# A six-phase kernel: a quarter of the state-space products move from VectorE to GpSimd, and one square of the matrix-memory phase is issued a unit later

## The chip, the cores and the metric

The kernel runs on one core of a Trainium2 chip. Its time is the device time of one execution in microseconds (us). The engines are named as in the profile: PE (TensorE), DVE (VectorE), ACT (ScalarE), POOL (GpSimd), SP (SyncE, which issues the DMAs here).

## The reference, cut to what matters

Eight layers are added one after the other to x, which has 4 x 1024 tokens of 128 channels. The change touches two of them: the state-space layer (`_L1_attn_a_ref`) and the matrix-memory layer (`_L1_attn_b_ref`).

```python
# state space: I = 256 channels, N = 16 states, 1024 tokens, 4 batches
conv = silu(sum(conv_w[k] * xp[:, k:k+T] for k in range(4)) + conv_b)
xpj = conv @ xproj_w
ts, Bm, Cm = xpj[..., :64], xpj[..., 64:80], xpj[..., 80:96]
delta = softplus(ts @ dt_w + dt_b)
def step(state, inp):
    h_t, d_t, g_t, B_t, C_t = inp
    new = exp(A * d_t[:, :, None]) * state + d_t[:, :, None] * B_t[:, None, :] * h_t[:, :, None]
    y = einsum('bin,bn->bi', new, C_t) + D * h_t
    return (new, y * g_t)
out = ssm @ out_w + out_b
...
# matrix memory: h from 8 heads of 16 channels
mu = mean(h, axis=-1); var = var(h, axis=-1)
h_norm = (h - mu) / sqrt(var + 1e-6) * outnorm_w
```

## The kernel before, in words

**The phases.** Eight phases run one after the other (`ORDER`). Each engine runs a program of its own, written by hand, and waits on semaphores; nothing reorders the instructions afterwards. The state-space phase is the fifth, the matrix-memory phase the seventh.

**State-space phase.** The sequence of 4 batches is cut into 8 halves of W = 512 tokens (`c` is 0 to 7; an odd half carries on the states of the even half before it, through `last`). A half has 16 turns, one for each state n; a turn has two units, one for each block of 128 channels. For a unit u:

- ACT writes exp(delta x A) into a PSUM bank (L1716, `s_da`);
- POOL multiplies `du` by a row of B that a DMA has broadcast over the partitions (L1624, `dbu`, `s_dbu`);
- DVE runs the recurrence over the 512 tokens (L1537, a scan, into `st`, `s_scan`), keeps the last column in even halves (L1546), and multiplies the states by C (L1552, from `st` and the PSUM bank CBANK into `sc`, `s_mult`);
- PE has put row n of C, broadcast over the partitions, in CBANK (L1793, `s_bc`), which is one bank, so it waits until the products of the turn before are done; and it adds `sc` to YBANK over the 16 turns with an identity matmul (L1801, "the sums", `s_acc`).

`st` and `sc` are rings of 4 units, `dbu` one of 6. `ssm_order` writes each engine's turns: at turn q it calls `front` for a turn ahead (POOL 2 turns ahead, ACT and PE 1), `back` for turn q, and the pieces of the preparation for the next half whose turn `SSM_AT` gives. POOL's pieces come ahead of `front`, those of the other engines behind `back`.

**The preparation** of half c+1 lies in the turns of half c. On PE: `h` (L1770) at turn 15 of the half before, the convolutions `c0` and `c1` (L1775) at turns 1 and 2, `g` at 3, `ts` (L1780) at 6, `bc` (L1784) at 7, `dt` (L1786) at 8. On ACT: the silu with two table loads at 6, `dt` (L1693, L1694) at 9, `exp` at 10, `ln` and `mid` (L1702, L1706) at 11. On POOL: `rest` (L1587) at 9, `low` (L1594) and `sum` (L1599) at 12, `delta` (L1606) at 13, `du` (L1611) at 14. Even halves 0, 2 and 4 also prepare a layer norm (`stats`, `pow`, `rms`, `xn`), in which DVE's `rms1` at turn 7 waits for POOL's `pow1`, and that for ACT's `xn0`; halves 2, 4 and 6 have PE's output product (`result`, L1752) at turn 10.

**The end of a half.** In turn 0 of the next half, behind its two scans, DVE's `finish` (L1529) reads YBANK and adds D x h. It waits for `s_acc` of all 32 units of the half that ended.

**SP** (`ssm_sync`) stores the 16 rows of B of a half in DRAM and reads them back, 2 rows at a time, broadcast to 128 partitions.

**Matrix-memory phase.** 8 chunks of 4 units (b = 0 to 3). `ml_order` calls on each engine, unit by unit: `weights` and `scores` of the unit ahead, `mid` and `back` of this unit, and a `post` piece of the chunk before. On DVE, `post` piece 0 is a chain of six instructions up to `hc` (L2007), and piece 1 starts with a sum over `sq` (L2012). ACT computes `sq`, the square of `hc`, in piece 0 (L2160). ACT's `weights` are the exponentials of the unit ahead (L2145), `mid` is the copy `oT` (L2155). DVE's `mid` is `um` (L1951). PE's `scores` (L2255) write four banks; for the second pair of them they wait for the `oT` and the `um` of the unit before.

## Time and profile before

| what | us |
| --- | --- |
| three runs: median, lowest, highest | 2409.56, 2404.99, 2412.84 |
| the profiled execution: its own time | 2401.92 |
| its span | 2400.2 |
| busy in the span: PE, DVE, ACT, POOL | 1961.5, 1622.4, 1261.8, 1193.0 |
| mean granted TensorE clock | 0.905 of full speed |

The profile is of one execution, whose own time is 7.64 us below the median of the three runs. A busy share is an average over eight phases that have different limits, so it tells nothing of what a change in one of them is worth: that is read from the order of time within the phase. In a timeline row the first number is the start, the second the length of the group, and the brackets at the end say how long the engine was idle ahead of it and what it then waited for. The order in time on one engine is that of its program.

### The profile page before, as it was taken

To read this page: it belongs to the slowest core of one execution; us is meant where nothing else is said; L and a number is where in the kernel's file an instruction comes from. 1 tells how busy PE (TensorE), PEld (TensorE's weight loads), DVE (VectorE), ACT (ScalarE), POOL (GpSimd) and SP (SyncE) were. 2 spreads that over 40 slices of the span, in tenths; PEclk is the share of its full clock that TensorE was granted. 3 is DMA by queue.
4 is the path that set the end of the run, shared out by engine and by line. 5 is a ranking of instruction groups with operands and counts; after the bars stand their busy time and mean duration, and the time that the engine had idled before them with its cause. 6 is when DMAs were issued, how large, how long until landed. Compare 5 with 4: busy or idle time off the path is not lost. (4 is left out here: it accounts for less than half of the span.)

```text
span 2400.2 us, 29591 instructions
## 1 busy us (share of the span) xinstructions
PE 1961.5 (82%) x8221; PEld 1265.2 (53%) x8221; DVE 1622.4 (68%) x3764; ACT 1261.8 (53%) x2154; POOL 1193.0 (50%) x1002
## 2 busy tenths in 40 slices
PE   7779999976999997677776877678884788977888
PEld 5657777754777774222332423246661455554666
DVE  5656666653666663589898899858874445545887
ACT  5356666632666665556564556246654233314665
POOL 1235555531555553577677788535551133323555
PEclk9789999968999998789999999979996788877999
DMA  5023333200333331111121111112220000002223
GB/s 148 1 73 107 98 103 102 89 1 27 102 100 103 97 107 36 54 53 64 52 71 53 62 62 62 35 62 74 78 71 1 1 1 0 1 1 61 72 80 106
DMA packets 82769, 148.29 MB, mean 62 GB/s; under 512 B 14960, under 2 KB 22350, under 8 KB 82638
## 3 DMA queue, kind: packets, MB, share of 16 engines
q1 hardware_dynamic: 82638, 146.78, 19.5%
q8 instruction: 54, 0.88, 0.2%
q14 instruction: 77, 0.63, 0.1%
HBM read 143.06 MB, written 3.67 MB: 61 GB/s over the span
## 5 line engine op out<-in xcount | busy, mean ns | idle before, releaser
L838 POOL TENSOR_TENSOR mlp_hl<-mlp_h,mlp_hh 128x512 fp32r<-128x512 f32 (+1 forms) x416 | 537.1, 1293 | 494.2 <-ACT mlp_hh L795 476.7
L795 ACT ACTIVATE mlp_hh<-mlp_h 128x512 fp32r<-128x512 f32 (+1 forms) x416 | 261.7, 629 | 260.6 <-PE bank L857 149.6
L855 PE MATMUL bank<-mlp_xh,f_hi 128*128 128x512 f32 x800 | 341.6, 427 | 35.1 <-DVE mlp_h L731 22.1
L1624 POOL TENSOR_TENSOR ssm_dbu<-ssm_du,ssm_bs 128x512 f32<-128x512 f32 x256 | 318.2, 1276 | 34.3 <-DVE ssm_st L1537 34.3
L719 DVE SCALAR_TENSOR_TENSOR bank<-bank,bu_sb,mlp_sil 128x512 f32<-128x512 f32 x256 | 193.8, 757 | 207.2 <-ACT mlp_sil L801 202.2
L856 PE MATMUL bank<-mlp_xl,f_hi 128*128 128x512 f32 x800 | 320.4, 400 | 0.0
L857 PE MATMUL bank<-mlp_xh,f_lo 128*128 128x512 f32 x800 | 318.9, 399 | 0.0
L731 DVE TENSOR_TENSOR mlp_h<-bank,mlp_wb 128x512 f32<-128x512 f32 x384 | 265.6, 692 | 30.1 <-issue 9.4
L1801 PE MATMUL bank<-ssm_sc,ident 128*128 128x512 f32 x512 | 263.9, 640 | 1.0 <-DVE ssm_sc L1552 1.0
L1716 ACT ACTIVATE bank<-ssm_delta,ssm_negA 128x512 f32<-128x512 f32 x256 | 171.3, 687 | 158.2 <-DVE ssm_st L1537 153.3
L439 POOL TENSOR_TENSOR ln_rstd<-ln_var,minus_half 128x4 f32<-128x4 f32 x64 | 64.7, 1011 | 296.9 <-DVE ln_var L435 247.2
L855 PEld LDWEIGHTS bank<-mlp_xh,f_hi 128*128 128x128 f32 x800 | 154.2, 193 | 110.1 <-DVE mlp_h L731 39.4
L801 ACT ACTIVATE mlp_sil<-bank,bg_sb 128x512 f32<-128x512 f32 (+1 forms) x272 | 186.3, 685 | 35.0 <-PE bank L857 34.5
L855 PE MATMUL bank<-mlp_hh,f_hi 128*128 128x512 f32 x400 | 162.8, 407 | 22.7 <-ACT mlp_yT L814 18.4
L1793 PE MATMUL bank<-ssm_bc,ssm_sel 96*128 96x512 bf16 x128 | 52.4, 409 | 152.6 <-DVE ssm_sc L1552 145.3
L1552 DVE TENSOR_TENSOR ssm_sc<-ssm_st,bank 128x512 f32<-128x512 f32 x256 | 163.9, 682 | 17.7 <-PE bank L1793 11.1
L857 PEld LDWEIGHTS bank<-mlp_xh,f_lo 128*128 128x128 f32 x800 | 153.8, 192 | 36.4
L856 PEld LDWEIGHTS bank<-mlp_xl,f_hi 128*128 128x128 f32 x800 | 154.9, 194 | 26.6
L1537 DVE TENSOR_TENSOR_SCAN ssm_st<-bank,ssm_dbu 128x512 f32<-128x512 f32 x128 | 149.8, 1209 | 17.1 <-POOL ssm_dbu L1624 16.2
L1537 DVE TENSOR_TENSOR_SCAN ssm_st<-bank,ssm_last,ssm_dbu 128x512 f32<-128x512 f32 x128 | 157.1, 1268 | 3.1 <-POOL ssm_dbu L1624 2.6
L857 PE MATMUL bank<-mlp_hh,f_lo 128*128 128x512 f32 x400 | 158.5, 396 | 0.0
L856 PE MATMUL bank<-mlp_hl,f_hi 128*128 128x512 f32 x400 | 158.0, 395 | 0.0
(409 smaller groups left out, 3544.2 us busy)
## 6 DMA issues: line engine op xcount, KB each, us to landing
mlp_wb<-mlp_rows SPq DMA_DIRECT2D x512, 128.0 KB, 2.9
ssm_bs<-ssm_rows SPq DMA_DIRECT2D x64, 512.0 KB, 3.6
mlp_wb<-mlp_rows SPq DMA_DIRECT2D x128, 256.0 KB, 3.2
X<-in_L_attn_a_x SPq DMA_DIRECT2D x4, 512.0 KB, 6.0
out<-X SPq DMA_DIRECT2D x8, 256.0 KB, 3.5
st<-in_L_ffn_w SPq DMA_DIRECT2D x3, 512.0 KB, 5.4
mlp_rows<-mlp_wT SPq DMA_DIRECT2D x16, 64.0 KB
ssm_in_w<-in_L_attn_a_in_w SPq DMA_DIRECT2D x1, 256.0 KB
```

Of the source, the lines that this page charges most:

```text
L719: ins = nc.vector.scalar_tensor_tensor(dst, bank[0:K, :], bu_sb[0:K, q:q + 1], D["sil"][0:K, slot % 2, :], ALU.add, ALU.mult)
L731: nc.vector.tensor_tensor(D["h"][:, slot % m.ring, :], UB[slot % m.ups][:, :], D["wb"][:, q % WB_RING, :], ALU.mult).then_inc(m_h, 1)
L795: nc.scalar.activation(D["hh"][0:K, b, :], D["h"][0:K, b, :], ACT.Copy).then_inc(m_hh, 1)
L801: ins = nc.scalar.activation(D["sil"][0:K, b, :], GB[b][0:K, :], ACT.Silu, bias=bg_sb[0:K, q:q + 1])
L838: nc.gpsimd.tensor_tensor(D["hl"][0:K, b, :], D["h"][0:K, b, :], D["hh"][0:K, b, :].bitcast(FP32), ALU.subtract).then_inc(m_hl, 1)
L855: nc.tensor.matmul(dst, weights(k, q, 0), hi, start=start, stop=False)
L856: nc.tensor.matmul(dst, weights(k, q, 0), lo, start=False, stop=False)
L857: return nc.tensor.matmul(dst, weights(k, q, 1), hi, start=False, stop=stop)
L1537: V.tensor_tensor_scan(D["st"][:, u % RING, :], DABANK[u % 3][:, :], D["dbu"][:, u % DBU_RING, :], D["last"][:, 2 * n + blk:2 * n + blk + ...
L1624: G.tensor_tensor(D["dbu"][:, u % DBU_RING, :], D["du"][:, c % 2, blk, :], D["bs"][:, g % 2, n % GROUP, :], ALU.mult).then_inc(s_dbu, 1)
L1716: S.activation(DABANK[u % 3][:, :], D["delta"][:, c % 2, blk, :], ACT.Exp, scale=D["negA"][:, blk, n:n + 1]).then_inc(s_da, 1)
L1801: T.matmul(YBANK[blk][:, :], ident[:, :], D["sc"][:, u % RING, :], start=(n == 0), stop=(n == SSM_N - 1)).then_inc(s_acc, 1)
```

## The change

In each half, the turns 2, 6, 10 and 14 (`APART`) have their products with C made by POOL:

- SP stores 32 rows (B and C) in DRAM in place of 16, and reads the row of C of such a turn back, broadcast, into the new ring `cs` of 2;
- DVE runs only the scans of such a turn, PE puts nothing in CBANK for it;
- POOL makes the two products of turn n at turn n+1, behind the `dbu` that it makes there for turn n+3;
- PE adds the products of such a turn one turn later, just ahead of those of the next turn;
- `st` becomes a ring of 6 units, and a scan that reuses the place of such a turn waits for POOL's products.

In the matrix-memory phase ACT's `sq` moves from `post` piece 0 to piece 1.

```diff
+        APART = (2, 6, 10, 14)
...
                 for g in range(GROUPS):
                     G = c * GROUPS + g
+                    if GROUP * g in APART:
+                        k = apart(c, GROUP * g)
+                        if k > 1:
+                            e.wait_ge(s_multp, 2 * (k - 1))
+                        e.dma_start(ssm["cs"][:, k % 2, :], row(ssm_rows[c % 2, SSM_N + GROUP * g]).to_broadcast([P, W])
+                                    ).then_inc(s_cs[k % 2], 16)
...
+                    back3 = c * SSM_N + n - 3
+                    if back3 >= 0 and back3 % SSM_N in APART:
+                        e.wait_ge(s_multp, 2 * apart(*divmod(back3, SSM_N)) + blk + 1)
...
-                e.wait_ge(s_bc, c * SSM_N + n + 1)
+                if n in APART:
+                    return
+                e.wait_ge(s_bc, dve_turns(c, n) + 1)
...
-            ssm_order("gpsimd", prep, 2, front, nothing)
+            def back(c, n):
+                if n - 1 not in APART:
+                    return
+                k = apart(c, n - 1)
+                e.wait_ge(s_cs[k % 2], 16 * (k // 2 + 1))
+                for blk in range(2):
+                    u = c * UNITS + 2 * (n - 1) + blk
+                    e.wait_ge(s_scan, u + 1)
+                    if u >= RING:
+                        e.wait_ge(s_acc, u + 1 - RING)
+                    G.tensor_tensor(D["sc"][:, u % RING, :], D["st"][:, u % ST_RING, :], D["cs"][:, k % 2, :],
+                                    ALU.mult).then_inc(s_multp, 1)
+
+            ssm_order("gpsimd", prep, 2, front, back)
...
             def back(c, n):
+
+                if n in APART:
+                    return
+                if n - 1 in APART:
+                    sums(c, n - 1)
+                sums(c, n)
...
             def post(c, par, piece):
-                if piece == 0:
-                    e.wait_ge(g_post, c * POSTS + (6 ))
+                if piece == 1:
+                    e.wait_ge(g_post, c * POSTS + 6)
                     nc.scalar.activation(D["sq"][:, :, :, :], D["hc"][:, :, :, :], ACT.Square).then_inc(g_sq, 1)
```

How it moves instructions is shown at three places.

POOL from `delta` (turn 13) of half 0 into half 1, before (L1624 is `dbu`, L1606 `delta`, L1611 `du`):

```order
L1606 TENSOR_TENSOR ssm_delta<-ssm_lz,ssm_ez 128x512 [waits s_sum,s_w]
L1606 TENSOR_TENSOR ssm_delta<-ssm_lz,ssm_ez 128x512 [waits s_sum]
L1624 TENSOR_TENSOR ssm_dbu<-ssm_du,ssm_bs 128x512 [waits s_scan] x2
L1611 TENSOR_TENSOR ssm_du<-ssm_delta,ssm_cv 128x512 [waits s_delta] x2
L1624 TENSOR_TENSOR ssm_dbu<-ssm_du,ssm_bs 128x512 [waits s_scan,s_du,s_bs0]
L1624 TENSOR_TENSOR ssm_dbu<-ssm_du,ssm_bs 128x512 [waits s_scan,s_du]
L1624 TENSOR_TENSOR ssm_dbu<-ssm_du,ssm_bs 128x512 [waits s_scan] x2
L1624 TENSOR_TENSOR ssm_dbu<-ssm_du,ssm_bs 128x512 [waits s_scan,s_bs1]
L1624 TENSOR_TENSOR ssm_dbu<-ssm_du,ssm_bs 128x512 [waits s_scan]
```

and now (L1649 is `dbu`, L1631 `delta`, L1636 `du`, L1662 the products):

```order
L1631 TENSOR_TENSOR ssm_delta<-ssm_lz,ssm_ez 128x512 [waits s_sum,s_w]
L1631 TENSOR_TENSOR ssm_delta<-ssm_lz,ssm_ez 128x512 [waits s_sum]
L1649 TENSOR_TENSOR ssm_dbu<-ssm_du,ssm_bs 128x512 [waits s_scan] x2
L1636 TENSOR_TENSOR ssm_du<-ssm_delta,ssm_cv 128x512 [waits s_delta] x2
L1649 TENSOR_TENSOR ssm_dbu<-ssm_du,ssm_bs 128x512 [waits s_scan,s_du,s_bs0]
L1649 TENSOR_TENSOR ssm_dbu<-ssm_du,ssm_bs 128x512 [waits s_scan,s_du]
L1649 TENSOR_TENSOR ssm_dbu<-ssm_du,ssm_bs 128x512 [waits s_scan] x2
L1662 TENSOR_TENSOR ssm_sc<-ssm_st,ssm_cs 128x512 [waits s_acc,s_scan,s_cs1]
L1662 TENSOR_TENSOR ssm_sc<-ssm_st,ssm_cs 128x512 [waits s_acc,s_scan]
L1649 TENSOR_TENSOR ssm_dbu<-ssm_du,ssm_bs 128x512 [waits s_scan,s_bs1]
L1649 TENSOR_TENSOR ssm_dbu<-ssm_du,ssm_bs 128x512 [waits s_scan]
```

The two products of turn 14 stand behind the four `dbu` of turns 0 and 1 of the next half, ahead of those of its turn 2.

PE from turn 15 of half 0 to turn 1 of half 1, before (L1793 writes CBANK, L1801 are the sums, L1770 is `h`, L1775 a convolution):

```order
L1793 MATMUL bank<-ssm_bc,ssm_sel 128x512 [waits s_mult,s_low]
L1801 MATMUL bank<-ssm_sc,ident 128x512 [waits s_mult] x2
L1770 MATMUL bank<-ssm_xT,ssm_in_w 128x512 [waits s_evac] x2
L1793 MATMUL bank<-ssm_bc,ssm_sel 128x512 [waits s_mult]
L1801 MATMUL bank<-ssm_sc,ident 128x512 [waits s_mult,s_y]
L1801 MATMUL bank<-ssm_sc,ident 128x512 [waits s_mult]
L1793 MATMUL bank<-ssm_bc,ssm_sel 128x512 [waits s_mult]
L1801 MATMUL bank<-ssm_sc,ident 128x512 [waits s_mult] x2
L1775 MATMUL bank<-ssm_hp,ssm_diag 128x512 [waits s_evac]
```

and now (L1833, L1852, L1808 and L1813 in the same order):

```order
L1833 MATMUL bank<-ssm_bc,ssm_sel 128x512 [waits s_mult,s_low]
L1852 MATMUL bank<-ssm_sc,ident 128x512 [waits s_multp] x2
L1852 MATMUL bank<-ssm_sc,ident 128x512 [waits s_mult] x2
L1808 MATMUL bank<-ssm_xT,ssm_in_w 128x512 [waits s_evac] x2
L1833 MATMUL bank<-ssm_bc,ssm_sel 128x512 [waits s_mult]
L1852 MATMUL bank<-ssm_sc,ident 128x512 [waits s_mult,s_y]
L1852 MATMUL bank<-ssm_sc,ident 128x512 [waits s_mult] x3
L1813 MATMUL bank<-ssm_hp,ssm_diag 128x512 [waits s_evac]
```

The sums of turn 14 wait for POOL, and those of turn 15 stand behind them; turn 2 has no CBANK of its own.

ACT in the matrix-memory phase, unit 0 to unit 1 of a chunk, before (L2160 is `sq`, L2145 the exponentials, L2155 `oT`):

```order
L2138 ACTIVATE ml_qT<-bank 128x512 [waits g_o]
L2159 ISA
L2160 ACTIVATE ml_sq<-ml_hc 128x512 [waits g_post]
L2142 REGISTER_ALU
L2145 ACTIVATE ml_D<-bank 128x512 [waits g_o,g_e]
L2145 ACTIVATE ml_D<-bank 128x512
L2148 ACTIVATE ml_v<-bank 128x8x16 [waits g_vk]
L2149 ACTIVATE ml_k<-bank 128x64
L2155 ACTIVATE ml_oT<-bank 128x256 [waits g_o,g_oT]
```

and now (L2211, L2196, L2206):

```order
L2189 ACTIVATE ml_qT<-bank 128x512 [waits g_o]
L2193 REGISTER_ALU
L2196 ACTIVATE ml_D<-bank 128x512 [waits g_o,g_e]
L2196 ACTIVATE ml_D<-bank 128x512
L2199 ACTIVATE ml_v<-bank 128x8x16 [waits g_vk]
L2200 ACTIVATE ml_k<-bank 128x64
L2206 ACTIVATE ml_oT<-bank 128x256 [waits g_o,g_oT]
L2182 REGISTER_ALU
L2189 ACTIVATE ml_qT<-bank 128x512 [waits g_o,g_b0]
L2210 ISA
L2211 ACTIVATE ml_sq<-ml_hc 128x512 [waits g_post]
```

`sq` has moved behind the exponentials and `oT` of unit 1's turn, and behind a `qT`.

## Rows read from the trace of the kernel before

**Rows 1.** Window: length, busy PE PEld DVE ACT POOL, granted clock, DMA share, GB/s

```profile
985.00:1550.00 565.00, 424.18 (x1007) 180.93 (x1007) 520.47 (x764) 314.96 (x455) 420.76 (x342) 0.94 0.17 58
```

**Rows 2.** By line, products and dbu: count, ns min/median/max, first and last start

```profile
L1552 DVE TENSOR_TENSOR ssm_sc<-ssm_st,bank x256: 674/680/690, 989.8 to 1547.4; 128x512 f32<-128x512 f32 x128
L1624 POOL TENSOR_TENSOR ssm_dbu<-ssm_du,ssm_bs x256: 1253/1272/1332, 985.8 to 1535.8; 128x512 f32<-128x512 f32 x128
```

**Rows 3.** Timeline of POOL, turns 12 to 15: start, us, instruction, idle before

```profile
1114.01 1.15 POOL L1594 TENSOR_TENSOR ssm_bc<-ssm_r,ssm_bc 32x512 bf16<-32x512 f32 x1 [3.96 <-ACT ssm_bc L1706]
...
1125.03 2.50 POOL L1611 TENSOR_TENSOR ssm_du<-ssm_delta,ssm_cv 128x512 f32<-128x512 f32 x2
1127.48 7.41 POOL L1624 TENSOR_TENSOR ssm_dbu<-ssm_du,ssm_bs 128x512 f32<-128x512 f32 x6
```

**Rows 4.** Timeline of DVE, turn 7 of half 1, then turn 0 of half 2

```profile
1092.46 2.45 DVE L1537 TENSOR_TENSOR_SCAN ssm_st<-bank,ssm_last,ssm_dbu 128x512 f32<-128x512 f32 x2
1094.94 1.28 DVE L1552 TENSOR_TENSOR ssm_sc<-ssm_st,bank 128x512 f32<-128x512 f32 x2
1096.14 2.45 DVE L1537 TENSOR_TENSOR_SCAN ssm_st<-bank,ssm_last,ssm_dbu 128x512 f32<-128x512 f32 x2
...
1128.85 2.45 DVE L1537 TENSOR_TENSOR_SCAN ssm_st<-bank,ssm_dbu 128x512 f32<-128x512 f32 x2 [1.07 <-POOL ssm_dbu L1624]
1131.22 1.38 DVE L1529 SCALAR_TENSOR_TENSOR ssm_y<-ssm_cv,ssm_D,bank 128x512 f32<-128x512 f32 x2
...
1133.83 2.33 DVE L1537 TENSOR_TENSOR_SCAN ssm_st<-bank,ssm_dbu 128x512 f32<-128x512 f32 x2
```

**Rows 5.** Timeline of PE: c0, dt, then CBANK and sums at the half's end

```profile
1074.60 3.60 PE L1775 MATMUL bank<-ssm_hp,ssm_diag 128*128 128x512 f32 x8
...
1102.19 1.98 PE L1786 MATMUL bank<-ssm_ts,ssm_dt_w 64*128 64x512 f32 x4
...
1127.93 0.38 PE L1793 MATMUL bank<-ssm_bc,ssm_sel 96*128 96x512 bf16 x1 [2.33 <-DVE ssm_sc L1552]
1128.15 1.88 PE L1801 MATMUL bank<-ssm_sc,ident 128*128 128x512 f32 x4
```

**Rows 6.** Timeline of ACT: last part of the preparation

```profile
1103.41 0.69 ACT L1693 ACTIVATE ssm_zr<-bank,ssm_dt_b 128x512 f32<-128x512 f32 x1 [0.78 <-PE bank L1786]
...
1112.67 1.27 ACT L1706 ACTIVATE ssm_bc<-ssm_r 32x512 bf16<-32x512 f32 x2
```

**Rows 7.** All starts of low (L1594), and what ended the waits of the products (L1552)

```profile
L1594 POOL TENSOR_TENSOR ssm_bc<-ssm_r,ssm_bc x8: 1146/1148/1155, 977.2 to 1471.1; 32x512 bf16<-32x512 f32 x8
...
  PE bank L1793: 11.1, 5
```

**Rows 8.** Timeline of PE in half 2, after a long idle

```profile
1175.50 0.61 PE L1793 MATMUL bank<-ssm_bc,ssm_sel 96*128 96x512 bf16 x1 [5.92 <-DVE ssm_sc L1552]
1175.90 3.62 PE L1801 MATMUL bank<-ssm_sc,ident 128*128 128x512 f32 x4
```

**Rows 9.** One small VectorE instruction with two SBUF inputs, by line

```profile
L1510 DVE TENSOR_TENSOR ln_rstd<-ln_rstd,ssm_ms x8: 162/1058/2292, 936.2 to 1324.3; 128x4 f32<-128x4 f32 x8
```

**Rows 10.** Timeline of PE in the matrix-memory phase

```profile
1989.60 0.60 PE L2234 MATMUL bank<-ml_causal,identb 128*128 128x512 bf16 x2
...
1995.28 0.71 PE L2255 MATMUL bank<-ml_qT,ml_kT 32*128 32x128 f32 x8 [2.94 <-ACT ml_oT L2155]
...
2003.74 1.27 PE L2255 MATMUL bank<-ml_qT,ml_kT 32*128 32x128 f32 x16
...
2009.60 1.26 PE L2255 MATMUL bank<-ml_qT,ml_kT 32*128 32x128 f32 x16
```

**Rows 11.** Timeline of ACT, same stretch

```profile
1993.07 0.63 ACT L2160 ACTIVATE ml_sq<-ml_hc 128x512 f32<-128x512 f32 x1 [4.27 <-DVE ml_hc L2007]
1993.60 1.07 ACT L2145 ACTIVATE ml_D<-bank 128x512 f32<-128x512 f32 x2
```

**Rows 12.** Timeline of DVE, same stretch

```profile
1992.95 0.29 DVE L1951 TENSOR_TENSOR ml_um<-bank,ml_blocks 128x136 f32<-128x136 f32 x1
```

More of the change, by code:

```diff
@@ L1408, in build, with dve_turns, apart @@
         PRODUCTS = ["h0", "h1", "c0", "c1", "g0", "g1", "ts", "bc", "dt0", "dt1"]
+        ST_RING = 6
+        APART = (2, 6, 10, 14)
+        def dve_turns(c, n):
+            return c * (SSM_N - len(APART)) + n - sum(a < n for a in APART)
+        def apart(c, n):
+            return c * len(APART) + APART.index(n)
         def product(c, what):
@@ L1591, in prep @@
                         e.wait_ge(s_dbu, (c - 1) * UNITS + 2 * (12 + 2))
+                        e.wait_ge(s_multp, 2 * (apart(c - 1, 10) + 1))
                     else:
```

26 lines of the change are left out of this document (17 added, 9 removed).

## The prediction

> **What bounds the kernel now.** I read the window of the state-space phase first, then the timeline of each engine over one whole half in order of time, then who waited for whom. The window [rows 1] shows DVE busy for 520.47 of 565 us. It looks like the bound, and POOL with 420.76 us looks as if it had room for the 64 products that the change gives it. The share hides that three chains run side by side with nearly the same length, and that they meet at the end of each half.
>
> DVE's own chain is a turn of 3.68 us (1092.46 to 1096.14) of which the two products take 1.20 us from start to start [rows 4]. The second chain is the preparation for the next half. It runs on PE from the convolution `c0` at 1074.60 to `dt` at 1102.19, 27.6 us [rows 5]. From there ACT goes from 1103.41 to the end of `mid` at 1113.94 [rows 6], and POOL's `low` starts at 1114.01 [rows 3]. POOL had waited for ACT there (3.96 us), so the end of this chain was late, not POOL. The third is POOL's chain after `low`: `du` at 1125.03, then six `dbu` from 1127.48, 1.23 us apart [rows 3]. DVE waits 1.07 us for the first of these before it starts turn 0 of the next half at 1128.85 [rows 4]. Then come `finish` at 1131.22, the two products, and turn 1 at 1133.83 [rows 4]. `c0` of the half after that stands behind the sums of turn 1, so the ring closes: `low`, POOL's chain, turn 0, `finish`, turn 1, `c0`, `dt`, ACT, `low`. I measure everything against `low`, whose eight starts lie between 977.2 and 1471.1 [rows 7]; what the change adds between one `low` and the next is what a half costs.
>
> In the matrix-memory phase the timelines show one wait a chunk. ACT sits 4.27 us until DVE's `hc` is ready, squares it at 1993.07, and only then takes the exponentials at 1993.60 [rows 11], although PE had filled their bank by 1990.20 [rows 10]. PE's scores wait for the `oT` behind them: it idles 2.94 us and restarts at 1995.28 [rows 10].
>
> **The change, part by part.**
>
> *Products of turns 2, 6 and 10.* DVE loses 1.20 us in each. From turn 1 to `low`, though, the pace is PE's and ACT's: `c0` to `dt` is 27.6 us of PE work that hardly pauses, and a product less on DVE takes none of it away. So I cost this saving at nothing while a preparation runs. That cover is gone only in the last half, which prepares nothing: there four turns give 4 x 1.20 = 4.8 us. Off the path, POOL's four pairs are 4 x 2.46 = 9.8 us a half, and those of turns 2 and 10 fall where it has time (it was idle ahead of `low`).
>
> *The products of turn 14.* On POOL they stand behind the `dbu` of turns 0 and 1 of the next half. Those four run from 1127.48 to 1132.4 [rows 3], so the first product ends at 1133.6 and the second at 1134.9. The sums of turn 14 wait for them, those of turn 15 stand behind, and `finish` needs all 32 units. On PE the sums of one turn took 1.88 us at 1128.15 [rows 5]. With three units left at 1134.9, `finish` could start at 1137.8 instead of 1131.22: +6.5 us. But PE is then idle for 5.4 us (1128.3 to 1133.7). In half 2 it had been idle 5.92 us, and its next four records took 3.62 us in place of 1.88 [rows 8]: the lower level of 1.2 GHz in place of 2.4. After the 2.33 us of idle at 1127.93 the next sums ran at the full rate [rows 5]. 5.4 is near 5.92, so I let the first turn's sums and part of the second's run slowly: `finish` at 1139.8, +8.6 us. The bounds are +6.5 (full clock) and +9.7 (both slow: 1133.7 + 7.24 = 1140.9). There are seven such boundaries: 7 x 8.6 = +60.
>
> *What the ring gives back.* `c0` stands behind the sums of turn 1; without a CBANK of turn 2 between, they overlap the products, 0.9 us sooner, in six halves: -5. In halves 2, 4 and 6 PE's output product held CBANK back. Now it starts earlier, since PE waits for no product of turn 10 there. Of the 11.1 us in five such waits [rows 7] I take 8 as gone: -8.
>
> *Turn 6 in halves 0, 2 and 4.* Its products stand on POOL behind `pow1`, which waits for ACT. PE's `bc` stands behind the sums of turn 6, and so `dt` comes about 2.9 us later than the delay of `pow1` alone would make it, less some 1.9 us that the shorter turns 2 and 6 give: +1 a half, +3.
>
> *SP and the rings.* The 32 reads of C are 256 KB each, issued behind a `bs` that has left already, and the DMA share is 0.17 [rows 1]; nothing. The new waits of the scans (`st`, 6 units) are for products made two turns before; nothing. If POOL ran over two turns late, DVE would pay there next.
>
> State space: +60 - 5 - 8 + 3 - 4.8 = **+45 us**.
>
> *Does POOL slow DVE?* The products on DVE took 674 to 690 ns [rows 2] in a phase in which POOL was busy for three quarters of the time [rows 1]; they read one operand from PSUM and are not held. The layer norm's tiny product of two SBUF operands took 162 ns at least and 2292 ns at most [rows 9]; there are few, and the delays of the halves above hold them. The Trainium skill speaks against such a move: "SBUF — State Buffer", section "SBUF: two separate sides", calls the pair of ports that GpSimd shares with VectorE an exclusive lock, held for a whole instruction, against VectorE's instructions with two SBUF inputs. By that rule applied to the scans and products too, each of the 64 moved products would hold DVE for its 1.23 us, and the state-space sum would be +124 rather than +45; rows 2 and the wording of the rule itself exclude it for operands in PSUM.
>
> *The square one unit later.* The exponentials can start at 1990.20. The scores then wait for `um`, which stands behind DVE's `hc`: 1992.95 + 0.29 = 1993.24 [rows 12]. So they restart at 1993.3, 2.0 us earlier than 1995.28. From 1995.28 to the next scores at 2003.74 PE needed 8.46 us, at the lower clock level; the ordinary unit is 5.86 us (2003.74 to 2009.60) [rows 10], of which 0.6 us had been done: 3.2 us more, if an idle of 1.0 us leaves the clock up, as 2.33 us did [rows 5]. That is 5.2 us for each of seven chunks: **-36 us**. The bounds are 7 x 2.0 = -14 and -38. What is late next is `um`.
>
> **Sum:** +45 - 36 = +9. The profiled execution took 2401.92 us, so 2411; the median of the runs is 7.64 above it, hence **2419 us**. A measurement of this kernel can tell about 0.3% (7 us) from no change.
>
> **The rivals**, on the median.
>
> 1. *The clock stays up at the boundaries.* Then 7 x 2.1 = 15 us less: +30 - 36 = -6, **2404 us**. For it: the 5.4 us of idle is less than 5.92. Against: the half rate there was plain.
> 2. *DVE is the pace after all* (the other side: faster). The place is turns 2 to 11: if `low` follows DVE's turn 10 and not PE's `dt`, all 32 pairs count, 32 x 1.20 = -38, beside the boundaries' +60: state space +22, and -36 makes -14, **2395 us**. It decides if PE's stretch from `c0` to `dt` becomes shorter than 27.6 us by over 1 us. For it: DVE is 92% busy. Against: that stretch has almost no gaps.
> 3. *The boundary costs nothing*: the sums of turn 14 are done in time. Then -38 - 36 = -74, **2335 us**. It would need POOL's products ahead of the `dbu` of turns 0 and 1, and the order has them behind; or a `low` so early that DVE isn't waiting.
> 4. *The clock falls in the matrix-memory phase as before*: only -14 there, +45 - 14 = +31, **2441 us**. For it: that wait still idles PE for 1 us right at that place.
>
> **How the numbers follow.** The forecast has 0.45, rival 1 0.15, rival 2 0.20, rival 3 0.08, rival 4 0.12. The forecast's own range, by the bounds of the boundaries (7 x 1.1 above) and of PE's waits, is 2408 to 2428. Faster than 2402 are rivals 2 and 3: 0.28. Within 0.3% (2402 to 2417) are most of rival 1 and the forecast's lower end: 0.22. The rest is slower: 0.50. The range reaches from 2388, a little below rival 2, to 2442, which takes in rival 4; it leaves out rival 3 and the tails, under 0.2.
>
> **What would show it.** Right: at each boundary DVE idle some 6 to 8 us ahead of `finish`, waiting for PE's sums, and these for POOL; the next turn 1 starts 27 to 29 us behind `low` (19.8 before); `dt` still some 27.6 us behind `c0`; DVE idle in turns 8 to 12; the distance from `low` to `low` longer by 3 to 9 us; slow PE records after the boundary. In the matrix-memory phase no wait of ACT for `hc`, PE idle about 1 us once a chunk, and chunks of some 25 us where they were 30. Wrong: `finish` starting at its old distance from `low`, `c0` to `dt` shorter, or the records behind that 1 us of idle still at half rate. A phase other than these two that moved by over 3 us would make the sum wrong too.

## The result, and the profile after the change

The changed kernel takes 2441.47 us (median; 2434.38 to 2443.14) against 2409.91 (2404.99 to 2412.84) on the same chip: a ratio of 1.0127, 95% interval 1.0101 to 1.0154. It is slower by 31.6 us. The sum had said slower by 9.

Two profiled executions are compared phase by phase, by starts of the same instruction. Their spans are 2400.2 us before and 2438.6 after, and the 38.4 between them divide as follows.

```
stretch                                         before     after      change
up to the first low                             977.2      974.7      -2.5
first low to last finish (state space)          572.35     643.85    +71.5
last finish to first hc                         381.4      381.2      -0.2
first hc to last hc (matrix memory)             204.8      174.5     -30.3
last hc to the end                              264.4      264.3      -0.1
```

So the matrix memory gave back nearly what was forecast (-36), and the state space took 26 us more than forecast (+45). The phases that the change doesn't touch didn't move by over 3 us between these two. Below, "the stretch" is first `low` to last `finish`; it is read for every experiment, since a whole time also carries what the other phases happened to do. In the fourteen profiled executions of this study the first `low` came between 974.3 and 985.5 us, though the phases ahead of it are the same code, and the matrix memory varies by more (last section). The stretch is steadier, not fixed: the same state-space code gave 572.35, 572.40 and 569.1 us, and the kernel with turns 2 and 10 gave 564.9 and 567.1, so differences of 2 to 3 us in it are read with care.

The windows of the changed kernel, state space and then matrix memory (length, busy PE PEld DVE ACT POOL, granted clock, DMA share, GB/s), answer to [rows 1]:

```profile
974.69:1618.54 643.85, 452.86 (x976) 189.21 (x976) 513.09 (x700) 319.46 (x459) 506.38 (x412) 0.83 0.19 64
1999.76:2174.26 174.50, 163.49 (x1365) 104.36 (x1362) 104.60 (x310) 61.22 (x155) 67.19 (x54) 0.92 0.00 1
```

DVE, which looked like the bound, is now busy for 513 of 644 us. PE's granted clock fell from 0.94 to 0.83. Nothing is saturated; the time has gone into waits of one engine for another. The page's row of the sums says for whom PE waits, and the products' group on POOL says it from the other side (count, ns min/median/max; then who waited, us, times):

```profile
L1852 PE MATMUL bank<-ssm_sc,ident 128*128 128x512 f32 x512 | 284.8, 698 | 71.0 <-POOL ssm_sc L1662 56.7
```

```profile
L1662 POOL TENSOR_TENSOR ssm_sc<-ssm_st,ssm_cs x64: 1255/1267/1314, 999.8 to 1613.4; 128x512 f32<-128x512 f32 x64
...
  PEld bank L1852: 78.3, 34
  PE bank L1852: 56.7, 15
```

**A boundary between halves.** POOL's timeline from `low` on (compare [rows 3]): four `dbu`, then the two products of turn 14.

```profile
1050.43 1.14 POOL L1619 TENSOR_TENSOR ssm_bc<-ssm_r,ssm_bc 32x512 bf16<-32x512 f32 x1 [2.69 <-ACT ssm_bc L1744]
...
1063.98 4.93 POOL L1649 TENSOR_TENSOR ssm_dbu<-ssm_du,ssm_bs 128x512 f32<-128x512 f32 x4
1068.87 2.49 POOL L1662 TENSOR_TENSOR ssm_sc<-ssm_st,ssm_cs 128x512 f32<-128x512 f32 x2
```

PE's timeline, over the same boundary and on to the preparation (compare [rows 5]):

```profile
1070.18 6.42 PE L1852 MATMUL bank<-ssm_sc,ident 128*128 128x512 f32 x8 [5.11 <-POOL ssm_sc L1662]
...
1084.21 3.60 PE L1813 MATMUL bank<-ssm_hp,ssm_diag 128*128 128x512 f32 x8
...
1091.52 3.60 PE L1852 MATMUL bank<-ssm_sc,ident 128*128 128x512 f32 x8
...
1102.86 3.51 PE L1818 MATMUL bank<-ssm_cv,ssm_xproj 128*64 128x512 f32 x4 [2.16 <-ACT ssm_cv L1714]
...
1113.75 1.98 PE L1824 MATMUL bank<-ssm_ts,ssm_dt_w 64*128 64x512 f32 x4
```

And DVE's (compare [rows 4]):

```profile
1065.36 2.50 DVE L1559 TENSOR_TENSOR_SCAN ssm_st<-bank,ssm_last,ssm_dbu 128x512 f32<-128x512 f32 x2 [1.02 <-POOL ssm_dbu L1649]
1076.64 1.41 DVE L1548 SCALAR_TENSOR_TENSOR ssm_y<-ssm_cv,ssm_D,bank 128x512 f32<-128x512 f32 x2 [8.79 <-PE bank L1852]
1077.96 1.28 DVE L1576 TENSOR_TENSOR ssm_sc<-ssm_st,bank 128x512 f32<-128x512 f32 x2
1079.16 2.46 DVE L1559 TENSOR_TENSOR_SCAN ssm_st<-bank,ssm_last,ssm_dbu 128x512 f32<-128x512 f32 x2
```

Read the three together. PE idles 5.11 us for POOL's product; the eight sums that follow take 6.42 us where eight took 3.60 at 1091.52; DVE idles 8.79 us until they are done. `finish` starts 26.2 us behind `low`, where it was 17.2 (1131.22 less 1114.01, [rows 3, 4]), and turn 1 of the next half 28.7 us behind where it was 19.8. The other six boundaries look alike: `finish` 26.2 to 26.4 us behind `low`, the eight sums in 6.4 to 6.6 us.

**A half with a layer norm** (halves 0, 2 and 4) holds something that the prediction barely counted. POOL's and PE's timelines in half 2 of the changed kernel:

```profile
1187.75 1.02 POOL L441 TENSOR_TENSOR ln_rstd<-ln_var,minus_half 128x4 f32<-128x4 f32 x1 [8.71 <-ACT ssm_xn L1683]
1188.74 2.48 POOL L1649 TENSOR_TENSOR ssm_dbu<-ssm_du,ssm_bs 128x512 f32<-128x512 f32 x2
1191.18 2.48 POOL L1662 TENSOR_TENSOR ssm_sc<-ssm_st,ssm_cs 128x512 f32<-128x512 f32 x2
...
1203.22 4.95 POOL L1649 TENSOR_TENSOR ssm_dbu<-ssm_du,ssm_bs 128x512 f32<-128x512 f32 x4
```

```profile
1192.49 6.71 PE L1852 MATMUL bank<-ssm_sc,ident 128*128 128x512 f32 x8 [6.57 <-POOL ssm_sc L1662]
1199.04 1.88 PE L1822 MATMUL bank<-ssm_cv,ssm_xbc 128*96 128x512 f32 x4
```

POOL waits 8.71 us for ACT ahead of `pow1` (L441), and the products of turn 6 stand behind it. PE waits for them 6.57 us, does the sums at half rate, and only then `bc` (L1822), which the next `low` needs. And DVE, a little later in this half:

```profile
1202.38 5.82 DVE L1529 TENSOR_TENSOR ln_rstd<-ln_rstd,ssm_ms 128x4 f32<-128x4 f32 x1
1208.23 0.16 DVE L1531 TENSOR_TENSOR ln_nb<-ln_nm,ln_rstd 128x4 f32<-128x4 f32 x1
```

A product of 4 columns takes 5.82 us, the next one 0.16. It ends at 1208.20, and POOL's row of `dbu` above ends at 1208.17; POOL had begun `rest`, the instruction ahead of that row, 0.27 us before the product. Of its kind [rows 9] showed 2292 ns at most.

**Matrix memory.** PE's timeline at the place of [rows 10], and who waited for `hc`:

```profile
2050.17 0.71 PE L2306 MATMUL bank<-ml_qT,ml_kT 32*128 32x128 f32 x8
2051.80 0.71 PE L2306 MATMUL bank<-ml_qT,ml_kT 32*128 32x128 f32 x8 [0.92 <-DVE ml_um L2002]
```

```profile
L2058 DVE SCALAR_TENSOR_TENSOR ml_hc<-ml_mu,ml_h x8: 692/692/693, 1999.8 to 2174.3; 128x512 f32<-128x512 f32 x8
...
  ACT ml_sq L2211: 6.6, 2
```

PE idles 0.92 us for `um` and runs on at the full rate; the wait of ACT for `hc` is 6.6 us in all where it was 37.0. From `hc` to `hc` the first four chunks took 25.4, 25.6, 25.4 and 25.2 us where they had taken 30.5, 30.9, 30.4 and 30.2.

In the last three it is different. The same instruction, L2331, before and behind PE's idle time of the sixth chunk, and the windows of the first four chunks and of the last three:

```profile
2123.96 0.56 PE L2331 MATMUL bank<-ml_S,ml_qT 128*128 128x68 f32 x4
...
2129.07 0.71 PE L2306 MATMUL bank<-ml_qT,ml_kT 32*128 32x128 f32 x8 [0.69 <-DVE ml_um L2002]
...
2130.93 0.96 PE L2331 MATMUL bank<-ml_S,ml_qT 128*128 128x68 f32 x4
```

```profile
1999.76:2102.40 102.64, 97.26 (x852) 62.05 (x849) 63.32 (x186) 39.74 (x100) 42.15 (x37) 1.00 0.00 1
2102.40:2174.26 71.86, 66.22 (x514) 42.32 (x514) 41.28 (x124) 21.48 (x55) 25.04 (x18) 0.81 0.00 1
```

The granted clock is 1.00 over the first four chunks and 0.81 over the rest. The fifth, sixth and seventh took 26.7, 27.4 and 18.8 us (31.4, 29.7 and 21.7 before).

### The profile page after: what moved, and what is told of

Its sections match the earlier page's. It is cut to its first block and busy times, and to the rows that moved or that the text cites. A ratio compares the mean times of both kernels' runs of the same rounds, so it can differ in the third digit from the quotient of the medians.

```text
span 2438.6 us, 29591 instructions
## 1 busy us (share of the span) xinstructions
PE 1971.8 (81%) x8189; PEld 1265.6 (52%) x8189; DVE 1615.6 (66%) x3700; ACT 1264.5 (52%) x2154; POOL 1270.1 (52%) x1066
## 5 line engine op out<-in xcount | busy, mean ns | idle before, releaser
L1852 PE MATMUL bank<-ssm_sc,ident 128*128 128x512 f32 x512 | 284.8, 698 | 71.0 <-POOL ssm_sc L1662 56.7
L1649 POOL TENSOR_TENSOR ssm_dbu<-ssm_du,ssm_bs 128x512 f32<-128x512 f32 x256 | 317.8, 1272 | 15.2 <-DVE ssm_st L1559 15.2
L733 DVE TENSOR_TENSOR mlp_h<-bank,mlp_wb 128x512 f32<-128x512 f32 x384 | 265.6, 692 | 30.2 <-issue 9.7
L1852 PEld LDWEIGHTS bank<-ssm_sc,ident 128*128 128x128 f32 x512 | 110.6, 224 | 218.5 <-issue 100.9
L441 POOL TENSOR_TENSOR ln_rstd<-ln_var,minus_half 128x4 f32<-128x4 f32 x64 | 64.6, 1009 | 288.5 <-DVE ln_var L437 244.8
L1559 DVE TENSOR_TENSOR_SCAN ssm_st<-bank,ssm_last,ssm_dbu 128x512 f32<-128x512 f32 x128 | 157.3, 1270 | 15.8 <-ACT bank L1754 9.3
L1576 DVE TENSOR_TENSOR ssm_sc<-ssm_st,bank 128x512 f32<-128x512 f32 x192 | 123.9, 682 | 18.7 <-PE bank L1852 7.9
```

What stands on the lines that cost most here:

```text
L733: nc.vector.tensor_tensor(D["h"][:, slot % m.ring, :], UB[slot % m.ups][:, :], D["wb"][:, q % WB_RING, :], ALU.mult).then_inc(m_h, 1)
L1559: V.tensor_tensor_scan(D["st"][:, u % ST_RING, :], DABANK[u % 3][:, :], D["dbu"][:, u % DBU_RING, :], D["last"][:, 2 * n + blk:2 * n + blk ...
L1649: G.tensor_tensor(D["dbu"][:, u % DBU_RING, :], D["du"][:, c % 2, blk, :], D["bs"][:, g % 2, n % GROUP, :], ALU.mult).then_inc(s_dbu, 1)
L1852: T.matmul(YBANK[blk][:, :], ident[:, :], D["sc"][:, u % RING, :], start=(n == 0), stop=(n == SSM_N - 1)).then_inc(s_acc, 1)
```

## The experiments

The theory after the comparison: the loss in the state space is (a) the boundaries, from POOL's queue, with part of it in PE's clock, (b) turn 6, through `pow1` in the halves with a layer norm, and (c) VectorE's small products of two SBUF operands, held while POOL runs; turns 2 and 10 give a little; and the square is worth its -30 to -36 by itself. The main rivals: all of (a) is the clock; (b) is only POOL's extra time; the two parts of the change disturb each other. Ratios are to the kernel before on the same chip. The distances from `low` to `low`, and from the last `low` to the last `finish`, for the kernels that leave turns out. `low` comes when DVE stands at turn 11 or 12, so column 1 runs from there in half 0 over the boundary to the same place in half 1; the ends of halves 2, 4 and 6 lie in columns 3, 5 and "last":

```
us                       0      1      2      3      4      5      6    last   stretch
before                 71.8   65.0   77.8   66.9   77.5   69.5   65.5   78.4   572.4
after (2, 6, 10, 14)   75.7   75.1   91.7   75.4   92.1   75.3   75.2   83.4   643.9
2, 6, 10               75.7   64.9   82.5   66.6   83.2   64.9   66.1   76.4   580.4
2, 10                  72.2   64.7   78.7   64.7   77.7   64.7   64.6   77.6   564.9
2, 6, 10, pow1 later   68.5   66.7   74.9   65.0   74.9   65.5   66.1   78.1   559.7
2, 10, norm on POOL    64.1   64.7   71.7   64.7   71.5   64.9   64.5   78.5   544.6
```

### The two parts of the change, each alone

The square alone, on the kernel before:

```diff
-                if piece == 0:
-                    e.wait_ge(g_post, c * POSTS + (6 ))
+                if piece == 1:
+                    e.wait_ge(g_post, c * POSTS + 6)
```

> The kernel before with only the square moved one unit later; the state-space phase is untouched. By my account (the two traces put the first hc to the last hc at 204.8 us before and 174.5 us after) this alone gives 30 us: about 2380. The rival, that part of this 30 comes from somewhere else in the changed kernel (a different clock state on entering the phase), gives only 14 to 20 us: 2390 to 2396. In the trace: chunks of 25.4 us, no wait of ScalarE for hc except at the last chunks.

Measured: 2372.11 us (2371.16 to 2376.25), ratio 0.985 (0.9813 to 0.9886); stretch 572.4; from first to last `hc` 171.8 us, 33 less than before. The square alone makes a kernel faster than before by 37 us.

The products alone, on the kernel after:

```diff
-                if piece == 1:
+                if piece == 0:
```

> The changed kernel with the square back in piece 0: only the products are moved. If the two parts add up, this is 2441 + 30 = 2471, 61 us above the kernel before. If they share something it is less.

Measured: 2489.95 us (2477.12 to 2490.49), ratio 1.0318 (1.0272 to 1.0364); stretch 643.85, the same as in the changed kernel to the hundredth. From first to last `hc` it took 216.1 us, 11 more than before, although that phase is then the code of before. So the stretch shows the products' cost (+71.5) cleanly, and the whole time carries something more: 2471 was expected. Whether the slower matrix memory follows from the moved products isn't shown; how far that phase moves by itself is told in the last section.

### Which turns cost

```diff
-        APART = (2, 6, 10, 14)
+        APART = (2, 6, 10)
```

> The changed kernel with turns 2, 6 and 10 on GpSimd and turn 14 back on VectorE. Theory one (the cost is the place of turn 14: finish waits for products that stand behind four dbu of the next half, and TensorE falls to its lower clock while it waits): the seven boundaries lose their wait of 8.8 to 9.0 us ahead of finish, so some 60 us go: about 2381 to 2387. Theory two (the cost is GpSimd's extra work itself, by the shared port and the later bc in the halves with a layer norm, spread over all the moved turns): a quarter of the 61 us goes: about 2426. If theory one holds but the halves with a layer norm keep their own cost from turn 6 (about 4 us each), the time is at the upper end, 2387 to 2395.

Measured: 2389.16 us (2380.41 to 2404.47), ratio 0.9916 (0.9894 to 0.9939); stretch 580.4. Turn 14 costs 643.85 - 580.4 = 63.5 us, and the table shows it at each boundary: 10.2, 9.1, 8.8, 8.9, 10.3, 9.1 and 7.0.

```diff
-        APART = (2, 6, 10, 14)
+        APART = (14,)
...
-                        e.wait_ge(s_multp, 2 * (apart(c - 1, 10) + 1))
+                        e.wait_ge(s_multp, 2 * apart(c - 1, 14))
```

> The changed kernel with turn 14 alone on GpSimd. Theory one: the boundaries cost as in the changed kernel, finish starts 26 us behind low in seven halves: 2380 + 55 to 60 = 2435 to 2440. Theory two: a quarter of 61 us: 2395.

Measured: 2433.47 us (2431.1 to 2438.52), ratio 1.0107 (1.007 to 1.0145); stretch 622.1. By itself turn 14 costs 622.1 - 572.4 = 49.8 us, 13.7 less than beside the others.

```diff
-        APART = (2, 6, 10, 14)
+        APART = (2, 10)
```

> The changed kernel with only turns 2 and 10 on GpSimd. Against e3_without_14 it takes turn 6 away as well. If turn 6 delays bc in the halves with a layer norm (its products stand behind pow1) and nothing else in turns 2 and 10 costs, this is 8 to 15 us faster than e3_without_14 and close to e1_square_only (2378 to 2383). If turn 6 costs nothing, the two are equal.

Measured: 2369.68 us (2363.96 to 2382.68), ratio 0.9873 (0.9827 to 0.992); stretch 564.85. So turn 6 costs 15.5 us, of which 3.5, 3.8 and 5.5 in columns 0, 2 and 4. Turns 2 and 10 give 7.5, most of it in columns 3 and 5; in the second pair of executions, further down, they give 2.0, and turn 6 costs 13.3 against that execution. In half 2 of this kernel `bc` starts at 1177.33, before POOL has done `pow1` (1177.69); with turn 6 it had stood behind it.

### Why a boundary costs 9 us

Twenty-two more matmuls of CBANK's row of the next half, where PE waits for POOL's product. They are extra work, and the CBANK matmul behind them writes the same rows again; they fill PE's second idle time at the boundary, the 5.11 us for POOL. The first one, 5.68 us for DVE's product of turn 15, stays.

```diff
                 e.wait_ge(s_mult, 2 * dve_turns(c, n))
+                if n == 0 and c:
+                    for _ in range(22):
+                        T.matmul(CBANK[:, :], ssm_sel[:, n, :], D["bc"][:, c % 2, :], start=True, stop=True)
```

> The changed kernel, and TensorE writes the row of turn 0 of the next half 23 times into the same bank (22 more matmuls, the same result, some 4.8 us) while it waits for GpSimd's products of turn 14. If the lower clock after 5.1 us of idle is a part of the boundary's cost, the eight records of sums at 6.42 us take 3.6 us, finish starts 2 to 2.8 us earlier at each of seven boundaries, and the kernel is 14 to 20 us faster than the changed one: 2422 to 2427. If the clock is no part of it: 2441.

Measured: 2442.63 us (2433.47 to 2449.76), ratio 1.0164 (1.0119 to 1.0209); stretch 628.1. PE's timeline at the first boundary of this kernel:

```profile
1073.33 7.05 PE L1835 MATMUL bank<-ssm_bc,ssm_sel 96*128 96x512 bf16 x22 [5.69 <-DVE ssm_sc L1576]
1080.21 0.38 PE L1836 MATMUL bank<-ssm_bc,ssm_sel 96*128 96x512 bf16 x1
1080.43 3.60 PE L1855 MATMUL bank<-ssm_sc,ident 128*128 128x512 f32 x8
```

The eight sums take 3.60 us instead of 6.42, and the stretch is 15.8 us shorter: 2.3 a boundary is the clock. That is the net of the edit. The extra matmuls began at a low rate themselves and took 7.05 us where 4.8 had been expected, so the sums start 1.0 to 2.0 us behind the end of POOL's first product. `finish` comes only 1.4 us earlier on average; the rest comes later in the half, where `ts` ran faster in several of them (1.90 us instead of 3.51 in half 1). So 2.3 can be somewhat too low. An estimate from the changed kernel comes to 2.5: POOL's second product ends at 1071.36, three more units of sums at the full rate (1.88 us for two) end at 1074.2, and `finish` started at 1076.64. The rest of the boundary's cost is not the clock. In the whole time nothing of the gain is seen: in the profiled execution the first `low` came 8.9 us later than in the changed kernel's, and the matrix memory took 2.7 us more.

The products of turn 14 one place earlier in POOL's queue, ahead of the `dbu` of turn 1 of the next half:

```diff
             def front(c, n):
                 g = c * GROUPS + n // GROUP
+                if n == 1 and c:
+                    products(c - 1, 14)
                 if n % GROUP == 0:
...
             def back(c, n):
-                if n - 1 not in APART:
-                    return
+                if n - 1 in APART and (n - 1 != 14 or c == HALVES_S - 1):
+                    products(c, n - 1)
```

> The changed kernel with the two products of turn 14 one place earlier on GpSimd: behind the dbu of turn 0 of the next half and ahead of those of turn 1, a move of 2.46 us. If the boundary's cost is GpSimd's queue ahead of these products, finish comes 2.46 us earlier in seven halves and TensorE is idle for 2.7 us and not 5.1: 17 us at the full rate of what is left, up to 30 if the clock stays up: 2411 to 2424. If another thing held finish: 2441.

Measured: 2425.13 us (2420.28 to 2441.47), ratio 1.0094 (1.0053 to 1.0136); stretch 620.8, 23.0 less, 3.3 a boundary. POOL's, PE's and DVE's timelines of this kernel:

```profile
1075.76 2.53 POOL L1667 TENSOR_TENSOR ssm_sc<-ssm_st,ssm_cs 128x512 f32<-128x512 f32 x2
```

```profile
1077.12 5.95 PE L1857 MATMUL bank<-ssm_sc,ident 128*128 128x512 f32 x8 [2.66 <-POOL ssm_sc L1667]
```

```profile
1083.10 1.40 DVE L1548 SCALAR_TENSOR_TENSOR ssm_y<-ssm_cv,ssm_D,bank 128x512 f32<-128x512 f32 x2 [5.87 <-PE bank L1857]
```

PE's wait for POOL fell from 5.11 to 2.66 us and DVE's from 8.79 to 5.87, for a move of 2.46 us: the place in POOL's queue sets the boundary. The sums at 1077.12 took 5.95 us: half rate for most of them, after an idle of 2.66 us.

### The small products and the port

The product of L1529 (`ln_rstd` by `ms2`) made by GpSimd instead of VectorE:

```diff
                 elif what[:-1] == "scale":
-                    e.wait_ge(s_rpow, i + 1)
-                    V.tensor_tensor(ln_rstd[:, :], ln_rstd[:, :], D["ms2"][:, :], ALU.mult).then_inc(s_rms, 1)
...
                 elif what[:-1] == "rpow":
...
+                    e.wait_ge(s_rpow, i + 1)
+                    G.tensor_tensor(ln_rstd[:, :], ln_rstd[:, :], D["ms2"][:, :], ALU.mult).then_inc(s_rms, 1)
```

> The changed kernel with the layer norm's 128x4 product of two SBUF operands (5.82 us on VectorE at turn 9 of half 2 while GpSimd ran dbu back to back) made by GpSimd itself, right behind its power. If VectorE is held by GpSimd there, the wait goes, turn 10 starts 4 to 5 us earlier in halves 2 and 4 and 0, and the kernel is 8 to 15 us faster: 2426 to 2433. If the long record only covers a wait for something else, no more than 2 us change.

Measured: 2439.17 us (2424.37 to 2458.29), ratio 1.0147 (1.0076 to 1.0219); stretch 635.5, 8.4 less. DVE's and POOL's timelines of this kernel in half 2:

```profile
1208.95 5.82 DVE L1529 TENSOR_TENSOR ln_nb<-ln_nm,ln_rstd 128x4 f32<-128x4 f32 x1
```

```profile
1201.96 0.20 POOL L1596 TENSOR_TENSOR ln_rstd<-ln_rstd,ssm_ms 128x4 f32<-128x4 f32 x1
...
1209.80 4.95 POOL L1649 TENSOR_TENSOR ssm_dbu<-ssm_du,ssm_bs 128x512 f32<-128x512 f32 x4
```

The 5.82 us went over, unchanged, to the next product of two SBUF operands, which had taken 0.16 us. It ends at 1214.77, POOL's four `dbu` at 1214.75. The delay belongs to whatever such instruction stands there, not to the one instruction. The whole time doesn't show the 8.4 us, and 2426 to 2433 had been expected: in the profiled execution the first `low` came 10.8 us later than in the changed kernel's.

### Turn 6 ahead of the power

On the kernel without turn 14, `pow1` one turn later in POOL's list, so that turn 6's products stand ahead of it:

```diff
-            "gpsimd": [("y0", 1), ("y1", 2), ("pow0", 3), ("rpow0", 4), ("bias", 5), ("pow1", 7), ("rpow1", 8), ("rest", 9),
+            "gpsimd": [("y0", 1), ("y1", 2), ("pow0", 3), ("rpow0", 4), ("bias", 5), ("pow1", 8), ("rpow1", 8), ("rest", 9),
```

> GpSimd makes the products of turns 2, 6 and 10, as in the run without turn 14, but its second power (the first of the square root's two pairs of powers) moves from turn 7 to turn 8, so that the products of turn 6 stand ahead of it and no longer wait for ScalarE's normalised rows. In the run without turn 14 the stretch from the first low to the last finish took 580.4 us, and with turns 2 and 10 alone 564.9: turn 6 costs 15.5. Theory: it costs that because in the halves with a layer norm TensorE's bc stands behind the sums of turn 6, these behind GpSimd's products, and these behind the second power; then this kernel comes to 564 to 570 us in the stretch. Rival: the cost is GpSimd's time and the port; then the stretch stays at 578 to 583, or, if the powers are now what is late (one turn later, some 8 us of DVE turns), it rises above 583.

Measured: 2369.1 us (2360.43 to 2378.1), ratio 0.9854 (0.9803 to 0.9905); stretch 559.7, 20.7 less, and lower than the 564 to 570 that the theory gave. The three halves with a layer norm lost 7.2, 7.6 and 8.3 us. POOL's and PE's timelines in half 2:

```profile
1157.42 2.49 POOL L1662 TENSOR_TENSOR ssm_sc<-ssm_st,ssm_cs 128x512 f32<-128x512 f32 x2
1164.03 1.02 POOL L441 TENSOR_TENSOR ln_rstd<-ln_var,minus_half 128x4 f32<-128x4 f32 x1 [4.12 <-ACT ssm_xn L1683]
```

```profile
1162.74 3.60 PE L1852 MATMUL bank<-ssm_sc,ident 128*128 128x512 f32 x8
1166.18 1.88 PE L1822 MATMUL bank<-ssm_cv,ssm_xbc 128*96 128x512 f32 x4
```

The sums wait for nobody and run at the full rate, and `bc` follows. DVE's small product was held 2.40 us there instead of 5.82. So the theory of `pow1` holds for these halves; the move gave more than turn 6 had cost, so `pow1`'s old place probably also held something in a kernel without turn 6. That kernel was not run.

### Is there a kernel better than both?

The kernel with turns 2 and 10, and the square alone, once more on one chip; their diffs stand above.

> Turns 2 and 10 on GpSimd and the square one unit later, once more, beside the square alone on the same chip. If what these two turns give back is real, the state-space stretch is 565 us, and the time is 7 us (0.3%) under that of the square alone, some 2365 to 2370; if it is lost elsewhere, the two kernels have the same time.

> The kernel of before with the square one unit later, nothing else: 2372 us, the state-space stretch 572.4 us as before the change, the matrix memory from first to last hc 168 to 178 us.

Measured: 2384.58 us (2359.87 to 2388.82), ratio 0.9885 (0.9835 to 0.9935), stretch 567.1, first to last `hc` 186 us; and 2370.24 us (2368.44 to 2371.53), ratio 0.9847 (0.9811 to 0.9883), stretch 569.1, first to last `hc` 171.7. The stretches differ by 2.0 us here and by 7.5 in the earlier pair; a gain from turns 2 and 10 in the whole time is not shown. The same kernel had 2369.68 us as its median in one series and 2384.58 in the other. Of the 19.3 us between the spans of the two profiled executions, 18.6 lie in the matrix memory.

Turns 2 and 10, `pow1` one turn later (the edit above), and both small products on GpSimd:

```diff
                 elif what[:-1] == "scale":
-                    e.wait_ge(s_rpow, i + 1)
-                    V.tensor_tensor(ln_rstd[:, :], ln_rstd[:, :], D["ms2"][:, :], ALU.mult).then_inc(s_rms, 1)
-                    e.wait_ge(s_rms, i * 4 + 4)
-                    V.tensor_tensor(ln_nb[:, :], ln_nm[:, :], ln_rstd[:, :], ALU.mult).then_inc(s_nb, 1)
+                    e.wait_ge(s_nb, i + 1)
...
+                    e.wait_ge(s_rpow, i + 1)
+                    G.tensor_tensor(ln_rstd[:, :], ln_rstd[:, :], D["ms2"][:, :], ALU.mult).then_inc(s_rms, 1)
+                    e.wait_ge(s_rms, i * 4 + 4)
+                    G.tensor_tensor(ln_nb[:, :], ln_nm[:, :], ln_rstd[:, :], ALU.mult).then_inc(s_nb, 1)
```

> Turns 2 and 10 on GpSimd, and the second power one turn later with the two small products of two SBUF operands after it (ln_rstd by ms2, ln_nm by ln_rstd) made by GpSimd itself. When only the first of them was moved, DVE's 5.82 us hold went over to the second, and the stretch still fell by 8.4 us with turn 14 in. Theory of the port: with both gone no small DVE operation is held behind GpSimd's outer products, and the stretch comes to 555 to 563 us (565 without), with DVE's operations of ln_rstd and ln_nb gone and no DVE operation of 4 columns above 2 us near dt. Rival: the hold is not on the path that sets the end when turn 14 is not on GpSimd, or the later power takes it back: 563 to 570.

Measured: 2356.56 us (2348.23 to 2368.24), ratio 0.9797 (0.9753 to 0.9842); stretch 544.6, beyond the 555 to 563 of the theory. The columns 0, 2 and 4 lost 8.1, 7.0 and 6.2 us against turns 2 and 10 alone, the others next to nothing (the last grew by 0.9): the edit works where the layer norm is. Which share is `pow1`'s place and which the small products isn't separated here; the run before gives `pow1`'s place 7.2 to 8.3 a half in a kernel with turn 6. It is the fastest kernel of the study, 13.7 us below the square alone, on the same chip. Whether the two moved turns have a part in that is not shown: `pow1` later and the small products on GpSimd weren't tried on the kernel with the square alone.

## Why the prediction was right or wrong

The direction was forecast. The size was wrong, +31.6 where the sum had +9, and most of that is in the state space: 71.5 where +45 was forecast. The 26 us between them are 3.5 from turn 14, 12.5 from turn 6, and 10 that the shorter turns were to give and didn't. The time lies in the range, 0.5 us under its upper end, and that is luck: the range went so far for the sake of rival 4, and the loss came about otherwise. The distances from `low` to `low` grew by 4.0, 10.1, 13.9, 8.5, 14.6, 5.8 and 9.7 us, not by 3 to 9.

*The products of turn 14: +60 forecast, 63.5 measured.* The mechanism and the size held, boundary by boundary, against the kernel without turn 14: there `finish` stands 17.3 to 17.8 us behind `low`, here 26.2 to 26.4, +9.0 where +8.6 was forecast. DVE is idle for 8.79 us ahead of it, where 6 to 8 was forecast, and turn 1 is 28.7 us behind `low`, within the 27 to 29. The clock's part was 2.1 each, and 15.8 / 7 = 2.3 was measured; rival 1, that the clock stays up, fell in the trace. Rival 3 fell with it. Turn 14 alone costs 49.8, 13.7 less, and the traces place most of the difference. In the kernel before, `finish` stood 19.2, 21.8 and 19.0 us behind `low` at the ends of halves 2, 4 and 6, where CBANK was late (below), 7.6 us over the 17.3 to 17.8 in all; turn 14's wait swallows these. So the +60 and the -8 could be added only with turns 2 and 10 moved too. Besides, with turn 14 alone the eight sums took 5.2 to 5.5 us at four boundaries, not 6.4 to 6.6.

*Turn 6: +3 forecast, 15.5 measured.* This is the term that was mis-sized most. The prediction saw the queue (`bc` behind the sums of turn 6, these behind `pow1`) and credited 1.9 us of it away. What it left out: the sums then run at half rate (6.71 us for eight instead of 3.60 at 1192.49), and DVE's product of two SBUF operands is held. In the changed kernel `bc` starts 73.5 us behind the last `low`, in the kernel before 53.7; `dt` 77.2 against 65.4. Nine of these come from the boundary: without turn 14 they are 64.3 and 68.1. How the 15.5 divides between the rate of the sums, the held product and the queue wasn't measured. Moving `pow1` behind the products took the cost away and more.

*What the ring gives back: -13 forecast (-5 and -8), with the last half's -4.8 nearly -18;* for turns 2 and 10, 7.5 measured in one pair of executions and 2.0 in the other. The -8 had its mechanism right. Near the end of half 2 of the kernel before, PE's output product stands ahead of CBANK, and DVE waits for it, 3.3 us behind the `low` at 1191.82:

```profile
1187.23 7.67 PE L1752 MATMUL bank<-ssm_out_w,ssm_yb 128*128 128x128 f32 x32
1194.73 0.38 PE L1793 MATMUL bank<-ssm_bc,ssm_sel 96*128 96x512 bf16 x1
```

```profile
1195.15 1.28 DVE L1552 TENSOR_TENSOR ssm_sc<-ssm_st,bank 128x512 f32<-128x512 f32 x2 [2.61 <-PE bank L1793]
```

The same wait is 4.30 us at 1342.14 and 2.60 at 1474.35, so it lies in columns 3, 5 and "last". There turns 2 and 10 gave 2.2, 4.8 and 0.8 us, 7.8 for a forecast of 8, and no wait for CBANK is left at these places. In the second pair it was 2.1, 1.0 and nothing. The -5 rested on `c0` starting 0.9 us sooner in six halves. It did start 0.7 us sooner behind `low` (24.9 us against 25.6 in column 1), but little of it reached the next `low`: columns 1 and 6 fell by 0.4 and 0.9 us, column 2 rose by 0.9. The last half of the changed kernel gave 2.2 from `finish` to `finish` (59.4 to 57.2) instead of 4.8: with three products on the other engine, DVE's second product of turns 4, 8 and 12 waits 0.81, 0.38 and 0.92 us for PE's sums.

*"`dt` still some 27.6 us behind `c0`"* missed: 29.5. The four matmuls of `ts` took 3.51 us at 1102.86 after an idle of 2.16 us. [Rows 5] had shown the full rate after 2.33 us of idle, and the prediction took from that row that an idle of this length leaves the clock up. One row wasn't enough for a rule; without turn 14 the same `ts` took 1.90 us after the same 2.16.

*"Does POOL slow DVE?", costed at nothing,* missed, in part. For scans and products of the turns it holds: one operand in PSUM, and the products' median is 681 ns (680 before, [rows 2]). For the small ones "there are few" was the error: few, but on the path of `low`. They took up to 5.82 us, and `w` (L1534), 1.22 us before, took 3.35 at 1121.76 in the changed kernel, begun 0.2 us after the first of POOL's two products of that turn. The Trainium skill, "SBUF — State Buffer", section "SBUF: two separate sides", says that VectorE's instructions with two SBUF inputs and GpSimd's that read SBUF exclude each other for a whole instruction. The trace agrees on who is held: 5.82 us against 0.16. It differs on how long: two products and an addition from 1188.80 on were let in after one instruction of POOL each (1.22, 1.18 and 1.19 us), but this one only at the end of the row of four. And the addition (L1526, a constant added to 128x4) has a single SBUF operand; it took 0.17 us elsewhere, so two operands are not what all the held ones have in common.

*Matrix memory: -36 forecast; -30.3 in the changed kernel, -33 with the square alone.* In the first four chunks every step held: `um` is late next, PE idles 0.92 us, the clock stays up, and a chunk gave 5.0 to 5.3 us (5.2 forecast). The last three gave 4.7, 2.3 and 2.9, and what failed there is the step "an idle of 1.0 us leaves the clock up": it fell behind idle times of 0.69 to 1.27 us. In the first execution with turns 2 and 10, where it fell only behind the last of them, these chunks took 25.0, 24.3 and 16.3 us instead of 26.7, 27.4 and 18.8, and the phase 167.3, a gain of 37.5. So rival 4 came true in part, for some 7 us of its 22. That the time measured is the one that it gave (2441) is chance; most of the distance comes by another route.

*Rival 2, DVE is the pace,* found little support: turns 2 and 10 give 7.5 us, in the second pair 2.0, of the 19 (16 x 1.20) that they would by it, and the stretch from `c0` to `dt` became longer, not shorter.

## What to carry to other kernels

An engine with a quarter of its time free is not free at the moment when its result is needed: an instruction moved to it costs its place in the queue, so look at what stands ahead of it there, and above all at a wait for a third engine (`pow1` here). Where several chains of equal length meet at a boundary, take work off the last step ahead of it, never put it behind something that belongs to the next round. And price the two halves of a change apart: here the square alone was worth 37 us, and the products cost that and 32 more; two turns moved instead of four, together with `pow1` later and the small products of the norm on GpSimd, came out 14 us below the square alone.
